# Chunks 1 to 3 of an adapter stage turned by VectorE block transposes and small DMAs, and a reordered opening

**Profiler page.** The page is one execution under the profiler, slowest core; times in us unless marked ns, Lnnn a source line. Parts: engine busy times, 40 slices in busy tenths (PEclk is TensorE's granted clock), DMA queues, the critical chain, the costliest instruction groups (busy, mean ns, idle before and its releaser), DMA issues.

```text
span 387.0 us, 4802 instructions
## 1 busy us (share of the span) xinstructions
PE 381.4 (99%) x1712; PEld 312.4 (81%) x1712; DVE 197.8 (51%) x310; ACT 171.2 (44%) x257; POOL 107.7 (28%) x78
## 2 busy tenths in 40 slices
PE   8999999999999999999999999999999999999996
PEld 6687787787888888888888888888888888888884
DVE  2864774365957566475433233585533332345522
ACT  3784745562254333554323432574333243454542
POOL 0575533744980999702000000500200000000000
PEclk9999999999999999999999999999999999999999
DMA  6965223100340222000100000000100000000101
GB/s 217 352 206 191 85 81 91 49 24 26 98 132 30 84 81 56 1 0 17 39 0 2 0 0 2 0 0 3 55 0 2 0 0 2 0 0 2 54 0 54
DMA packets 10455, 19.69 MB, mean 51 GB/s; under 512 B 3650, under 2 KB 4802, under 8 KB 10434
## 3 DMA queue, kind: packets, MB, share of 16 engines
q1 hardware_dynamic: 10288, 18.89, 15.0%
q10 hardware_dynamic: 146, 0.52, 0.4%
HBM read 17.31 MB, written 2.10 MB: 50 GB/s over the span
## 4 chain that ended last, share of the span: by engine, by line
PE 95%; DVE 1%; SPq 1%; DMA 1%; issue 1%; ACT 0%; DVEq 0%
PE ps L384 30%; PE ps L386 30%; PE ps L385 30%; PE ps L452 1%; PE ps L398 1%; DVE z L799 1%; SPq L239 1%; DMA l0c<-l_c 1%; PE ps L438 1%; PE ps L427 0%; PE ps L421 0%; PE ps L486 0%; PE ps L411 0%; PE ps L492 0%; PE ps L487 0%
## 5 line engine op out<-in xcount | busy, mean ns | idle before, releaser
L849 DVE TENSOR_TENSOR hid<-ps,hid 128x512 f32<-128x512 f32 x64 | 44.2, 690 | 92.4 <-PE ps L386 82.3
L713 ACT ACTIVATE hh<-hid 128x512 fp32r<-128x512 f32 x64 | 40.5, 632 | 97.9 <-DVE hid L849 97.9
L857 DVE TENSOR_TENSOR hl<-hid,hh 128x512 fp32r<-128x512 f32 x64 | 55.1, 861 | 35.9 <-ACT hh L713 35.4
L709 ACT ACTIVATE hid<-ps 128x512 f32<-128x512 f32 x64 | 38.1, 596 | 53.0 <-PE ps L386 51.6
L951 DVE TENSOR_TENSOR hl<-hid,hh 128x512 fp32r<-128x512 f32 x32 | 23.3, 727 | 38.8 <-ACT hh L743 38.8
L384 PE MATMUL ps<-x1h,eh 128*128 128x512 f32 x96 | 37.6, 392 | 0.0
L736 ACT ACTIVATE hid<-ps,l3b 128x512 f32<-128x512 f32 x32 | 22.1, 690 | 34.8 <-PE ps L386 33.4
L386 PE MATMUL ps<-x1l,eh 128*128 128x512 f32 x96 | 37.4, 390 | 0.0
L385 PE MATMUL ps<-x1h,el 128*128 128x512 f32 x96 | 37.4, 390 | 0.0
L385 PE MATMUL ps<-x1h,sl 128*128 128x512 f32 x96 | 37.4, 390 | 0.0
L386 PE MATMUL ps<-x1l,sh 128*128 128x512 f32 x96 | 37.4, 390 | 0.0
(11 more groups left out here) (137 smaller groups left out, 762.5 us busy)
## 6 DMA issues: line engine op xcount, KB each, us to landing
raw<-l_e SPq DMA_DIRECT2D x16, 384.0 KB, 3.1
raw<-l_s SPq DMA_DIRECT2D x8, 384.0 KB, 3.0
out<-xs SPq DMA_DIRECT2D x8, 256.0 KB, 2.1
raw<-l_w SPq DMA_DIRECT2D x8, 224.0 KB, 2.4
xs<-x SPq DMA_DIRECT2D x3, 512.0 KB, 5.2
z<-x_tok SPq DMA_DIRECT2D x3, 512.0 KB, 7.1
xs<-x ACTq DMA_DIRECT2D x1, 512.0 KB, 3.3
g0s<-g SPq DMA_DIRECT2D x1, 512.0 KB, 6.3
```

The source lines that it names most:

```text
L709: act.activation(hid[:, s % 2], up[s % 2][:, 0], ACT.Gelu_apprx_tanh).then_inc(l1_gelu, 1)
L713: act.activation(hh[:, slot(i, s)], hid[:, s % 2], ACT.Copy).then_inc(l1_hi, 1)
L849: dve.tensor_tensor(hid[:, s % 2], up[s % 2][:, 1], hid[:, s % 2], ALU.mult).then_inc(l1_mul, 1)
L857: dve.tensor_tensor(hl[:, slot(i, s)], hid[:, s % 2], hh[:, slot(i, s)].bitcast(F32), ALU.subtract).then_inc(l1_split, 1)
```

**Starting point.**

| what | before |
|---|---|
| median of 3 runs | 388.86 us (388.69 to 388.92) |
| the profiled execution, its own time | 389.12 us |
| its span | 387.0 us |
| TensorE matmul busy (PE) | 381.4 us, 99% |
| TensorE weight load busy (PEld) | 312.4 us, 81% |
| VectorE busy (DVE) | 197.8 us, 51% |
| ScalarE busy (ACT) | 171.2 us, 44% |
| GpSimd busy (POOL) | 107.7 us, 28% |
| TensorE in the chain that ended last | 95% |

**Reference program.**

```python
x = x + L0(x)   # adapter: LayerNorm(x + relu(x @ W1 + b1) @ W2 + b2) * gamma + beta
x = x + L1(x)   # two gated FFNs (one expert, one shared), gelu(x @ wi0) * (x @ wi1) @ wo, width 1024,
                # mixed by a softmax gate taken from token 0 of each sequence
x = x + L2(x)   # x @ W.T + b of the subject
x = x + L3(x)   # gelu(x @ W1 + b1) @ [W2 | We of the subject] + [b2 | be], width 1024
```

**Modification.** Chunk 0 is still turned by TensorE. For chunks 1 to 3 VectorE transposes the 32x32 blocks of normalized z into the space of chunk 0's z (`l0_flip_blocks`), and 16 DMAs from SyncE carry the blocks back into the chunk's z in their places (`spread_blocks`), in 256 runs of 128 bytes each. `l0_finish` reads z from SBUF where it read PSUM, and waits for all 16. There is one space for the blocks, so the flip of a chunk waits until the chunk before it is spread. Chunk 3's adapter moves to earlier steps. In the opening, x goes into PSUM by transposes (before, by products with the identity that add to zeros), the small ids are loaded ahead of x, and the constants of the first language come in two DMAs, W1 and the columns first, W2 behind them.

```diff
 NT = T // P
 ROW = 128
+Q = 32
+NQ = P // Q
 TPB = NT // KB
 
...
-L0_PART = [slice(0, L0_B1 + 1), slice(L0_W1, L0_COLS)]
+L0_PART = [slice(L0_W1, L0_B1 + 1), slice(L0_W1, L0_COLS)]
...
-        l0_h_ps = [ps[:, n, 0:TPB * P] for n in (0, 4, 6, 5)]
+        l0_h_ps = [ps[:, n, 0:TPB * P] for n in (0, 4, 6, 6)]
         l0_first = [ps[:, n, 0:D] for n in (2, 3, 6, 7)]
-        l0_a_ps = [[ps[:, n], ps[:, m]] for n, m in ((2, 3), (5, 4), (6, 7), (4, 5))]
-        l0_t_ps = [ps[:, n:n + KB, :] for n in (0, 6, 4, 4)]
+        l0_a_ps = [[ps[:, n], ps[:, m]] for n, m in ((2, 3), (5, 4), (6, 7), (6, 7))]
+        l0_t_ps = ps[:, 0:KB, :]
+
+        blocks = z[:, 0].rearrange("p n d -> p (n d)").rearrange("p (q m t) -> p q m t", q=NQ, t=Q)
+        turned = [z[:, c].rearrange("p n (k t) -> p (n k) t", k=KB) for c in range(NC)]
...
 
+            def load_piece(q, source):
+                sp.wait_ge(pieces_split, q - SLOTS + 1)
+                sp.dma_start(raw[:, q % SLOTS, 0:source.shape[-1]], source).then_inc(raw_landed[q % SLOTS], 16)
+
+            def spread_blocks(c):
+
+                sp.wait_ge(l0_flip, c)
+                for a in range(NQ):
+                    for q in range(NQ):
+                        sp.dma_start(turned[c][q * Q:(q + 1) * Q, :, a * Q:(a + 1) * Q],
+                                     blocks[a * Q:(a + 1) * Q, q]
+                                     ).then_inc(turn_landed[c], 16)
+
...
-            load_l0(0, sp.value_load(ids[0:1, LANG:LANG + 1], min_val=0, max_val=l0_c.shape[0] - 1))
+            lid = sp.value_load(ids[0:1, LANG:LANG + 1], min_val=0, max_val=l0_c.shape[0] - 1)
+            load_l0(0, lid)
+            w2 = slice(L0_W2, L0_W2 + D)
+            sp.dma_start(l0c[:, 0, w2], l0_c[bass.ds(lid, 1), :, w2].rearrange("e p n -> (e p) n")).then_inc(w2_landed, 16)
             load_x(1)
...
                 sp.dma_start(l3bo[:, b], l3_bo[bass.ds(sid[b], 1)].rearrange("e p n -> (e p) n")).then_inc(const_landed, 16)
             load_pieces(Q_S, NF, rows(l1_s))
+            spread_blocks(1)
             load_l2(Q_L2A, 0)
-            load_pieces(Q_L3, NF, rows(l3_w))
+            spread_blocks(2)
+            for j in range(SLOTS):
+                load_piece(Q_L3 + j, rows(l3_w)(j))
+                if j == SLOTS - 2:
+                    spread_blocks(3)
+            load_pieces(Q_L3, NF, rows(l3_w), first=SLOTS)
             load_we(Q_WE0, 0)
...
                 if c == 3:
-                    pe.wait_ge(l0_x1, KB * 3)
+                    pe.wait_ge(l0_z, KB * 2)
                 for k in range(KB):
...
                         mm = pe.matmul(l0_first[n][:, k * P:(k + 1) * P], xs[:, 0, k, n * P:(n + 1) * P], ident[:],
-                                       start=False, stop=False)
+                                       start=(k == 0), stop=False, is_transpose=True)
                     if n == NT - 1:
...
                         mm.then_inc(l0_a, 1)
 
-            def l0_turn(c, between=()):
-                if c == 1:
-                    pe.wait_ge(l0_z, KB * 2)
-                if c == 2:
-                    pe.wait_ge(e_saved, 1)
+            def first_turn(between):
                 for n in range(NT):
-                    pe.wait_ge(l0_norm, NT * c + n + 1)
+                    pe.wait_ge(l0_norm, n + 1)
                     for k in range(KB):
-                        mm = pe.transpose(l0_t_ps[c][:, k, n * P:(n + 1) * P], z[:, c, n, k * P:(k + 1) * P], ident[:])
+                        mm = pe.transpose(l0_t_ps[:, k, n * P:(n + 1) * P], z[:, 0, n, k * P:(k + 1) * P], ident[:])
                         if n == NT - 1:
                             mm.then_inc(l0_t, 1)
                     if n in between:
                         l0_adapted(1, [n])
 
 
-            WOVEN = {0: [(l0_adapted, 1, range(TPB, NT))], 3: [(l0_adapted_pair, 2)], NF - 1: [(l0_turn, 1)],
-                     NF + 2: [(l0_turn, 2)], NF + 3: [(l0_hidden, 3)], NF + 4: [(l0_adapted_pair, 3)]}
+            WOVEN = {0: [(l0_adapted, 1, range(TPB, NT))], 3: [(l0_adapted_pair, 2)],
+                     5: [(l0_hidden, 3)], 6: [(l0_adapted_pair, 3)]}
 
 
             pe.wait_ge(warm_ready, 1)
-            for n in range(NT):
-                pe.matmul(l0_first[n], warm[:], warm[:, 0:1].to_broadcast([P, D]), start=True, stop=False)
+            keep_busy(9)
+            l0_hidden(0)
             pe.wait_ge(ident_ready, 1)
-            pe.wait_ge(x_landed[0], 16)
-            first_tokens(range(TPB))
-            l0_hidden(0)
-            first_tokens(range(TPB, NT))
+            first_tokens(range(NT))
+            pe.wait_ge(w2_landed, 16)
             first_adapted()
             l0_hidden(1)
             keep_busy(2)
-            l0_turn(0, between=range(TPB))
+            first_turn(between=range(TPB))
             l0_hidden(2)
...
                 if is_chunk(i, 0) and s == 0:
                     pe.wait_ge(l0_z, KB)
                 if is_chunk(i, 0) and s == NF:
-                    pe.wait_ge(l0_x1, KB * 2)
+                    pe.wait_ge(l0_z, KB * 3)
                 if is_chunk(i, 1) and s == 0:
                     pe.wait_ge(e_saved, 1)
-                    pe.wait_ge(l0_x1, KB * NC)
...
                     l1_up(1, s, 0)
-                    if s == 0:
-                        l0_turn(3)
                     if s < LAG:
...
 
+            act.dma_start(ids_s[:], ids[:]).then_inc(ids_landed, 16)
             act.dma_start(xs[:, 0], x[0]).then_inc(x_landed[0], 16)
-            act.dma_start(ids_s[:], ids[:]).then_inc(ids_landed, 16)
             act.wait_ge(eps_ready, 1)
...
             WOVEN = {0: [(upper_half, 3), (l0_add_beta, 1)], 1: [(upper_half, 4), (l0_relu_pair, 2)],
                      2: [(upper_half, 5), (l0_add_beta, 2)], 3: [(upper_half, 6)], 4: [(upper_half, 7)],
-                     5: [(upper_half, Q_S)], 6: [(l0_deviation, 1), (l0_deviation, 2), (upper_half, Q_S + 1)],
-                     NF + 3: [(l0_relu_pair, 3), (upper_half, Q_S + 6)], NF + 4: [(upper_half, Q_S + 7), (l0_add_beta, 3)],
-                     S1 - 2: [(l0_deviation, 3)]}
+                     5: [(upper_half, Q_S), (l0_relu_pair, 3)], 6: [(l0_deviation, 1), (l0_deviation, 2), (upper_half, Q_S + 1)],
+                     NF + 3: [(upper_half, Q_S + 6), (l0_deviation, 3)], NF + 4: [(upper_half, Q_S + 7)]}
             WOVEN.update({s: [(upper_half, Q_S + s - 5)] for s in range(NF - 1, NF + 3)})
+            WOVEN[NF].append((l0_add_beta, 3))
 
...
 
+            def first_finish():
+
+                dve.wait_ge(l0_xb, 1)
+                for k in range(KB):
+                    dve.wait_ge(l0_t, k + 1)
+                    dve.scalar_tensor_tensor(xs[:, 0, k], l0_t_ps[:, k], l0c[:, 0, L0_GAMMA + k:L0_GAMMA + k + 1],
+                                             xs[:, 0, k], ALU.mult, ALU.add).then_inc(l0_x1, 1)
+
+            def l0_flip_blocks(c):
+
+                dve.wait_ge(l0_norm, NT * (c + 1))
+                if c == 1:
+                    dve.wait_ge(l0_t, KB)
+                else:
+                    dve.wait_ge(turn_landed[c - 1], 16 * NQ * NQ)
+                dve.transpose(blocks.rearrange("p q m t -> p m q t"),
+                              z[:, c].rearrange("p n (k q t) -> p (n k) q t", k=KB, t=Q)).then_inc(l0_flip, 1)
+
             def l0_finish(c):
 
                 dve.wait_ge(l0_xb, c + 1)
+                dve.wait_ge(turn_landed[c], 16 * NQ * NQ)
                 for k in range(KB):
-                    dve.wait_ge(l0_t, KB * c + k + 1)
-                    dve.scalar_tensor_tensor(xs[:, c, k], l0_t_ps[c][:, k],
-                                             l0c[:, c // CPB, L0_GAMMA + k:L0_GAMMA + k + 1], xs[:, c, k],
-                                             ALU.mult, ALU.add).then_inc(l0_x1, 1)
+                    dve.scalar_tensor_tensor(
+                        xs[:, c, k].rearrange("p (n t) -> p n t", n=NT), z[:, c, :, k * P:(k + 1) * P],
+                        l0c[:, c // CPB, L0_GAMMA + k:L0_GAMMA + k + 1],
+                        xs[:, c, k].rearrange("p (n t) -> p n t", n=NT),
...
-            l0_finish(0)
+            first_finish()
...
             WOVEN_FIRST = {1: [(l0_tile_stats, 1, 0)], 2: [(l0_tile_stats, 1, 1)], 4: [(l0_add, 2, 0)],
                            5: [(l0_tile_stats, 2, 0)], 6: [(l0_tile_stats, 2, 1), (l0_moments, 2)],
-                           NF + 5: [(l0_add, 3, 0)], S1 - 2: [(l0_tile_stats, 3, 1)]}
+                           NF - 1: [(l0_flip_blocks, 1)], NF: [(l0_add, 3, 1)], NF + 2: [(l0_flip_blocks, 2)],
+                           NF + 3: [(l0_moments, 3)], NF + 6: [(l0_flip_blocks, 3)]}
             WOVEN = {0: [(l0_add, 1, 1)], 2: [(l0_moments, 1)], 4: [(l0_add, 2, 1)],
-                     NF - 2: [(l0_normalize, 1)], NF - 1: [(l0_normalize, 2)], NF: [(l0_finish, 1)],
-                     NF + 2: [(l0_finish, 2)], NF + 5: [(l0_add, 3, 1), (l0_tile_stats, 3, 0)],
```

(19 more changed lines are left out.)

**Forecast.** The prediction took TensorE, busy 99% of the span, to bound the kernel: 388.86 us less 3.6 us (3.3 turns, 0.3 opening) plus 1.7 us of waits, about 387.0 us, range 385.0 to 391.5 us.

**After the run.** The edit cost 2.6% of the run time.

The kernel after takes 399.9 us (399.6 to 400.21, 4 runs) against 388.89 us before (4 runs): a ratio of 1.0265, 95% interval 1.0239 to 1.0291. It is 11 us slower, outside the range forecast. The span of the profiled execution is 397.7 us, where it was 387.0 us.

What follows compares the result with a forecast made beforehand.

Steps and rivals of the forecast that it cites:

- What the turns of chunks 1 to 3 cost TensorE: Layer 0, chunks 1 to 3: dropping their transposes from TensorE saves 0.88, 1.28 and about 1.1 us, 3.3 us together.
- Where the first spread starts: Chunk 1: the first spread is issued behind the last shared piece, which waits for GpSimd until about 57.4 us.
- A spread takes 16 x 0.43 + 2: Chunks 1 to 3: sixteen issues at 0.43 us are 6.9 us, the last landing some 2 us later, about 9 us.
- Of VectorE's waits about 1.7 us reach TensorE: VectorE waits at flip 2, finish 2 and finish 3; about 1.7 us reaches TensorE, chiefly at chunk 0's last steps.
- The strongest way to the other side: Spreads: if 4,096 runs of 128 B per chunk take 12 us, waits chain, about 394 us; slower was given 0.27.
- The opening gains 0.3 us: Opening: constants' first DMA carries a third of the columns, transposes replace full products; 0.3 us saved.

**Why the prediction was wrong.**

The forecast was 387.0 us, in a range of 385.0 to 391.5 us; the kernel took 399.9 us, 11 us more than before. In what follows a flip is VectorE's transpose of a chunk's 32x32 blocks, a spread the DMAs that carry these blocks to their places, and a finish VectorE's multiply and add into x, which waits for the spread. The main cause is the number of DMAs in a spread. Sixteen DMAs from SBUF to SBUF, issued one after another by SyncE, follow each other every 0.65 us, and 1.94 us pass until the last lands: 11.7 to 11.9 us a chunk. VectorE waits for them three times in its program order (8.0, 3.0 and 7.3 us), and TensorE waits for VectorE (8.05 us in three pauses). From the first spread to the products for the gate the chain that ended last runs 59.3 us without a product of TensorE, and these products come 10.6 us later than before, of the 10.7 us by which the span grew.

With the same 512 KB a chunk carried in 4 DMAs in place of 16 the kernel took 386.8 us, ratio 0.9935 to the kernel before; the blocks stay in their partitions there, so it shows the time and not the turn. With 16 DMAs of 1 KB runs in place of 128 byte runs it took 398.9 us.

- *What the turns of chunks 1 to 3 cost TensorE: 3.3 us.* Right. From the first product of layer 1 to the products for the gate the kernel before took 91.4 us, and the kernel with 4 DMAs a spread 89.5 us with one pause of 1.4 us in it: 3.2 us less of work.
- *Where the first spread starts: about 57.4 us, behind the last shared piece.* Right: 57.67 us.
- *A spread takes 16 x 0.43 + 2, about 9 us.* This is the step that failed first. The 0.43 us was the duration of one load out of memory, without the time to the next issue, and these issues take 0.61 us, 0.65 us from one to the next. The landing was right, 1.94 us.
- *Of VectorE's waits about 1.7 us reach TensorE.* Wrong by a large factor, and only in part by the step before: TensorE lost 13.3 us, 8.05 us of it in pauses. The three waits were named rightly (flip 2, finish 2, finish 3). An estimate from the trace: three spreads of 8.9 us would make its chain 8.7 us shorter, as each of the three waits is longer than what its spread would lose. The kernel would then take some 391.2 us. So of the 12.9 us that the forecast missed, 8.7 us are the duration of the spreads, and 4.2 us the price put on spreads of 9 us. Which part of the layout behind the 1.7 us was short stays open. The trace has VectorE's own steps in the chain behind the landings, 10.2 us from the second landing to the next spread and 12.4 us from the third landing to the products for the gate. The forecast placed the cost chiefly at the last steps of chunk 0; one pause of the three, 2.96 us, lies there. That normalize 3 costs something there was right: a pause of 1.4 us behind it stayed when the spreads were short.
- *The strongest way to the other side: a spread of 12 us, and then 394 us.* The condition came true, the price was too low, and the reason given was not the one: the rival blamed the short runs, and the run with 1 KB runs, at 398.9 us, shows that they are not what took the time. Its price of up to three us for each us of a spread fits the chain, which holds all three spreads; what was low is the 387.0 us for spreads of 9 us.
- *TensorE's clock*, which the forecast did not name, fell behind each pause of 2.5 to 3.0 us. Products then started every 0.43 us in place of 0.23 us, 5.2 us in all. This was no cost of its own. With 1 KB runs the profiled execution lost 1.7 us to the clock and stood 10.3 us in pauses, with spreads nearly as long. Its span was 396.5 us, and the other executions of that kernel, at a lower mean clock, had spans of 396.3 to 396.9 us. TensorE waited for VectorE at the end of the stretch in both kernels, 1.68 us there and 0.19 us in the kernel after.
- *The opening gains 0.3 us.* Alone it took 388.73 us against 389.1 us (0.1 to 1.0 us gained). In the traces the first product of layer 1 starts behind the landing of chunk 2's x: 0.1 us sooner with the opening alone, 0.6 us sooner with short spreads, and no sooner in the whole change. So the 0.3 us is neither shown nor excluded.

By TensorE's time the sum is 8.05 us of pauses and 5.2 us of clock less 3.3 us of turns, 9.9 us of the 10.7 us between the two spans. Of the remaining 0.8 us, 0.2 us is TensorE's wait for the gate; the rest was not traced to rows.

The Trainium skill's "DMA: Bandwidth & Descriptors", section "Rules for kernel authors", advises to coalesce many small transfers, as below 64 KB one pays mostly overhead. The runs agree: 32 KB and 128 KB landed in 1.9 and 2.1 us. The same page of the Trainium skill, section "Why small descriptors are slow (HBM only)", says of the penalty of small descriptors that SBUF to SBUF transfers do not suffer it. By the time the runs agree: the issues of the first spread took 10.6 us with runs of 128 bytes and 10.1 us with runs of 1 KB, and a DMA landed in 1.9 and 1.8 us. By the DMA engines' own time they do not: in a stretch of 4 us with nothing but a spread the engines were busy 0.29 of the time with the short runs and 0.19 with the long ones, both at 49 GB/s. Here that time was to spare.

**What to carry to other kernels.**

Price a group of small DMAs by its count times the spacing of such issues back to back, and by one landing; the bytes and the runs added little here. Where their consumer is an engine that works in program order, follow the chain over that engine's own steps to the point where the bounding engine needs it again, and compare the two arrivals there: 116.9 us over the long spreads, against 103.9 us for TensorE with spreads of 4.6 us. Do not add TensorE's lower clock to that; it only took time in which TensorE would have waited. Moving 3.3 us off the busiest engine pays only while the new route is shorter than the slack of the engine that now waits: with a spread of 4.6 us 2.3 us were gained, with 11.9 us it cost 11 us. Whether 4 DMAs can carry the blocks across partitions, and so make the turn itself, was not tried, nor were issues shared between two queues.

**What the runs showed of the hardware.**

An issue from SBUF to SBUF held SyncE's queue for 0.59 to 0.61 us in the median, whether it moved 32 KB or 128 KB, over 32 or 128 partitions, in runs of 128 bytes or 1 KB. Most loads from memory took 0.33 to 0.44 us in the kernel after, some 0.46 to 0.74 us, and five of them issued back to back from 23.22 us on followed one another every 0.41 to 0.49 us. What makes the difference was not tried. The granted clock fell behind pauses of TensorE of 2.5 to 4.05 us, and was 1.00 in the stretches behind pauses of 1.2 to 2.0 us. VectorE's transpose of 128x1024 float32 in 32x32 blocks took 1.23 us. Its four normalizing operations took 1.38 us with GpSimd mostly idle and 4.68 us with GpSimd at work throughout; that the one makes the other slow was not tried.
